# Router products behind the first up group of the second tile, rows turned into banks 2 and 3, places one block later

## The chip, the cores and the metric

One NeuronCore of a Trainium2 chip runs the program. The metric is the device time of one execution in microseconds; the median of the runs is given. Five engines work side by side, each through its own instructions in order: TensorE (PE; its weight loads are PEld), VectorE (DVE), ScalarE (ACT), GpSimd (POOL), and SyncE (SP), which issues transfers. They wait for each other through semaphores. TensorE writes its results into eight PSUM banks.

## What is computed

Input x has 64 x 128 tokens of width 256. The reference, cut to what matters:

```
x = x + norm_adj @ (layernorm(x) @ weight) + bias       # one 128 x 128 adj for each of 64 blocks
h = layernorm(x)
logits = h @ Wg + bg                                    # 8 experts
top_vals, top_idx = top_k(logits, 2); probs = softmax(top_vals)
for e in experts:                                       # as written: all experts, weight 0 if not chosen
    y += gate[:, e] * ((silu(h @ W1[e]) * (h @ W3[e])) @ W2[e])
x = x + y
```

W1 and W3 are 256 x 512, W2 is 512 x 256, for each of 8 experts.

## The kernel before

The kernel sends each token only to its two experts. It works in **groups** of 4 x 128 tokens (16 groups, `G` = 4) and in **expert tiles** of 256 rows of one expert (`TILE`; 71 tiles in all). Phase one makes, for a group: the graph product (`z`, `gnn`, lines 1271 to 1288), the residual h1 (line 851), the second layer norm, and its rows as two fp16 parts, a high one (ScalarE, line 685) and a low one (GpSimd, `low_parts`, line 520). TensorE then **turns** the rows (`turn_rows`, line 1302, 16 transposes into two banks, one bank for each half of the group, 8 each). ScalarE copies the first bank to SBUF (line 666), VectorE the second (`take_rows`, line 870). The **router** products (line 1320, 12 for each half) give logits in bank 4. VectorE's `route` (lines 876 to 903) takes the two best experts and the picks. TensorE's `picks_before` (lines 1328 to 1334) counts the picks that stand before each token. VectorE's `places` (lines 909 to 916) turns the counts into the places of the rows. GpSimd's `scatter` (line 548) writes each row of the group to DRAM into its two experts' regions: eight indirect transfers for a group.

An **expert tile** loads its rows turned (`load_tile`, SyncE, line 423). TensorE multiplies them in four **up groups** of 12 matmuls, one for each 128 of the 512 hidden columns (`hc` 0 to 3, line 1416), up group hc into bank hc. ScalarE makes silu (line 637), VectorE the product with the other side, `hid` (line 1131), ScalarE its high fp16 cast (line 627) and VectorE its low one (line 1117). The 24 **down** products (line 1387) of a tile come behind the up groups of the next tile. VectorE scales them to y (line 1150) with a gate (line 1142), and GpSimd adds y into the output with two indirect transfers (`add`, line 562). The `target` of a tile (line 1110) is the place of its rows; it waits until the adds of the tile before last have landed.

Groups 0 to 5 are done ahead without tiles (steps 0 to 5, `lead_step`). From **step 6 to 15** each step n does the graph product of group n, then tile a = 2(n - 6), then the turning and routing of group n - 1, then tile b = a + 1, in which `picks_before` and `places` of group n - 1 stand as `midway`. Step 16 is the end step: two tiles and the routing of group 15, without a graph product. The order is written out by hand, for each engine in its own block. In steps 6 and 12, and after the end step, VectorE also works out a table of the next tiles. After that come the other 49 tiles, in a loop.

What stands around the change:

- TensorE, step n: z and gnn of group n; up groups of a; down of the tile before a; a wait for the first two hid of a (`hid_ready >= a * HC + 2`); `finish` (turn both halves into banks 0 and 1, then router of both halves); up groups 0 and 1 of b; `picks_before`; up groups 2 and 3 of b; down of a.
- VectorE, step n: tile a; target of a; its half of the rows; y of the tile before a; gate of a; `route`; tile b with `places` ahead of hid 2; target of b; y of a; gate of b.
- GpSimd, step n: low parts of group n - 1; add of the tile before a; `note`; scatters of group n - 1; add of a. The first scatter waits for `places_ready`.

Each half of `turn_rows` waits for the low parts of its two blocks (`low_ready`); the router waits for `rows_taken` of its half.

Of the kernel before, what the change touches and what calls it, by code (L numbers as in the profile page):

```python
# [41 lines left out]
def build(nc, x, adj, gnn_w, gnn_b, wg, bg, w1, w3, w2, out):  # L42
# [14 lines left out]
    HC = HID // P  # L57
# [13 lines left out]
    LEAD = 5  # L71
# [27 lines left out]
    with ExitStack() as ctx:  # L99
# [242 lines left out]

        def turn_bank(n, half):

            return bank[LEAD_TURN[half] if n < LEAD else half]

        def scattered_rows(engine, groups):

# [447 lines left out]
        def _(dve):  # L796
# [312 lines left out]
                    dve.wait_ge(y_added, adds_before(i - 1))  # L1109
                nc.vector.tensor_copy(target[:, par, 0:parts(i)], staged[:, par, 0:parts(i)]).then_inc(target_ready, 1)  # L1110

            def tile(i, par, midway=lambda: None, before_y=lambda: None):

                def low(hc):
                    dve.wait_ge(hid_high, i * HC + hc + 1)
                    s = slice(0, width(i))
                    nc.vector.tensor_tensor(hh[:, par, 1, hc, s], hid[:, hc, s], hh[:, par, 0, hc, s],  # L1117
                                            ALU.subtract).then_inc(hid_low, 1)

                read_meta(i, par)  # L1120
                for hc in range(HC):

                    if hc == 1 and is_last(i):
                        scale_y(i - 1, 1 - par)
                    if hc == 2:
                        midway()
                    dve.wait_ge(silu_ready, i * HC + hc + 1)
                    if not is_first(i):

                        dve.wait_ge(hid_low, (i - 1) * HC + hc + 1)  # L1130
                    nc.vector.scalar_tensor_tensor(hid[:, hc, 0:width(i)], bank[hc][:, TILE:TILE + width(i)],  # L1131
                                                   up_scale[:, 0:1], silu[:, hc % 2, 0:width(i)], ALU.mult, ALU.mult
                                                   ).then_inc(hid_ready, 1)
                    if hc >= 1:
                        low(hc - 1)
                low(HC - 1)
                take_target(i, par)
                before_y()
                if not is_first(i) and not is_last(i):
                    scale_y(i - 1, 1 - par)  # L1140
                dve.wait_ge(tanh_ready, i + 1)
                nc.vector.tensor_scalar(gate[:, par, 0:parts(i)], tanh[:, par, 0:parts(i)], 1.0, y_scale[:, 0:1], ALU.add, ALU.mult
                                        ).then_inc(gate_ready, 1)
# [73 lines left out]
            def step(n, par, kind):  # L1217
                if kind == "end":
                    tile(*early(n, par, 0), before_y=lambda: take_rows(n - 1))
                    route(n - 1, 1 - par)  # L1220
                    tile(*early(n, par, 1), midway=lambda: places(n - 1, 1 - par))
                elif kind == "tiles":
                    first_of_kind = is_first(n, LEAD + 2)
                    if first_of_kind:
                        low_weights(5)
                    residual(n, par, range(0, 2))
                    if not first_of_kind:
                        inverse(n - 1, 1, std2_ready, norm2_ready)
                    if n + 1 < NG:
                        statistics1(n + 1, 1 - par)  # L1230
                    if first_of_kind:
                        places(n - 2, par)
                        low_weights(6)
                    residual(n, par, range(2, G))
                    if first_of_kind:
                        low_weights(7)
                    if n + 1 < NG:
                        inverse(n + 1, 0, std1_ready, norm1_ready)
                    tile(*early(n, par, 0), before_y=lambda: take_rows(n - 1))
                    route(n - 1, 1 - par)  # L1240
                    if n == NG - 1:
                        inverse(n, 1, std2_ready, norm2_ready)
                    tile(*early(n, par, 1), midway=lambda: places(n - 1, 1 - par))
                elif n == LEAD:
                    last_lead_step(n, par)
                else:
                    lead_step(n, par)
# [7 lines left out]
        def _(pe):  # L1255
# [134 lines left out]
                                                  stop=(hc == HC - 1 and j == len(terms) - 1))  # L1390
                mm.then_inc(down_ready, 1)

            def tile(i, par, w=None, h1_taken=None, midway=lambda: None):


                if is_last(i):
# [7 lines left out]
                for hc in range(HC):  # L1404
                    if not is_first(i):

                        pe.wait_ge(hid_ready, (i - 1) * HC + hc + 1)
                    if hc == 2:
                        midway()
                    if hc == 2 and h1_taken is not None:  # L1410

                        pe.wait_ge(h1_done, h1_taken)
# [10 lines left out]

            def finish(n, par):

                turn_rows(n, par, 0)
                turn_rows(n, par, 1)
                router(n, 0)
                router(n, 1)

# [13 lines left out]
            def step(n, par, kind):  # L1444
                if kind == "end":
# [2 lines left out]
                    tile(a, a_par)  # L1448
                    w = weights_of(b)

                    pe.wait_ge(hid_ready, a * HC + 2)
                    finish(n - 1, 1 - par)
                    tile(b, b_par, w, midway=lambda: picks_before(n - 1, 1 - par))
                    counts(NG, len(ENDS) + 1)
                elif kind == "tiles":
                    a, a_par = early(n, par, 0)
# [12 lines left out]
                    tile(a, a_par, w, (n + 1) * G)  # L1469
                    w = weights_of(b)  # L1470

                    pe.wait_ge(hid_ready, a * HC + 2)
                    finish(n - 1, 1 - par)
                    tile(b, b_par, w, midway=lambda: picks_before(n - 1, 1 - par))

                    pe.wait_ge(hid_ready, b * HC + 2)
                else:
# [60 lines left out]
```

## Time and profile before

| what | value |
|---|---|
| median of 3 runs | 804.52 us (804.26 to 807.26) |
| profiled execution | 803.7 us, its span 801.9 us |
| TensorE busy | 718.7 us, 90% of the span |
| VectorE busy | 537.8 us, 67% |
| ScalarE busy | 415.3 us, 52% |
| GpSimd busy | 403.7 us, 50% |
| mean granted TensorE clock | 0.961 of full speed |
| steps 6 to 16 | from 129.6 to 404.7 us |

The profiled execution's own time is 1.8 us longer than its span, which counts from the first to the last instruction. In the timelines a row is the start in us, the length in us, the engine, the line, the operation, what it writes and reads, how many instructions were merged, and in brackets the idle time ahead of it with what ended it. Matmuls overlap in the pipeline, so the start of one row to the start of the next is what a group costs TensorE. A row "<-issue" names no engine as what ended the idle time.

### The profile page before, as it was taken

To read this page: it belongs to the slowest core of one execution; us is meant where nothing else is said; L and a number is where in the kernel's file an instruction comes from. 1 tells how busy PE (TensorE), PEld (TensorE's weight loads), DVE (VectorE), ACT (ScalarE), POOL (GpSimd) and SP (SyncE) were. 2 spreads that over 40 slices of the span, in tenths; PEclk is the share of its full clock that TensorE was granted. 3 is DMA by queue.
4 is the path that set the end of the run, shared out by engine and by line. 5 is a ranking of instruction groups with operands and counts; after the bars stand their busy time and mean duration, and the time that the engine had idled before them with its cause. 6 is when DMAs were issued, how large, how long until landed. Compare 5 with 4: busy or idle time off the path is not lost.

```text
span 801.9 us, 22611 instructions
## 1 busy us (share of the span) xinstructions
PE 718.7 (90%) x6559; PEld 619.7 (77%) x6561; DVE 537.8 (67%) x1946; ACT 415.3 (52%) x1007; POOL 403.7 (50%) x419
## 2 busy tenths in 40 slices
PE   4986455999999999999999999999999999999972
PEld 3875334788887887888788888888888888888962
DVE  4678896778777877687886656556565655656542
ACT  3767793566675766677524434343443434444431
POOL 2267342766676667566665534343443434343332
PEclk9998767899999999999999999999999999999997
DMA  8983152365554656354465555453535445353431
GB/s 283 373 323 109 65 134 74 119 125 128 149 134 96 134 127 140 85 109 102 82 122 129 112 93 75 62 80 57 81 55 78 67 66 75 57 77 56 66 48 20
DMA packets 146562, 87.52 MB, mean 109 GB/s; under 512 B 97585, under 2 KB 138162, under 8 KB 146482
## 3 DMA queue, kind: packets, MB, share of 16 engines
q1 hardware_dynamic: 120306, 50.54, 26.5%
q0 software_dynamic: 26176, 35.94, 24.4%
q8 instruction: 47, 0.77, 0.4%
q14 instruction: 33, 0.27, 0.1%
HBM read 21.88 MB, written 46.47 MB: 85 GB/s over the span
## 4 chain that ended last, share of the span: by engine, by line
DMA 25%; issue 16%; PE 11%; DVE 10%; POOL 4%; ACT 1%; POOLq 1%; DVEq 0%; ACTq 0%
DMA out_dram<-y,target 25%; PE bank L1416 6%; DVE y L1150 5%; POOL out_dram L562 3%; PE bank L1387 3%; PE bank L1288 1%; POOL routed L548 1%; DVE shared L1117 1%; DVE shared L1131 1%; PE bank L1271 1%; PE bank L1320 0%; ACT rows_t L666 0%; DVE stats L832 0%; POOL rows L520 0%; DVE h L851 0%
## 5 line engine op out<-in xcount | busy, mean ns | idle before, releaser
L1416 PE MATMUL bank<-xt,weights 128*128 128x256 f16 (+1 forms) x3408 | 383.1, 271 | 11.1 <-DVE weights L971 9.9
L1416 PEld LDWEIGHTS bank<-xt,weights 128*128 x3408 | 327.5, 98 | 54.3 <-issue 13.1
L562 POOL DMA_INDIRECT out_dram<-y,target x138 | 215.9, 1565 | 270.6 <-DVE y L1150 233.1
L637 ACT ACTIVATE silu<-bank,silu_scale 128x256 f32<-128x256 f32 (+1 forms) x284 | 131.9, 465 | 172.3 <-PE bank L1416 127.7
L1387 PE MATMUL bank<-weights,shared 128*128 x1656 | 192.9, 273 | 4.8 <-DVE shared L1117 1.8
L1387 PEld LDWEIGHTS bank<-weights,shared 128*128 128x128 f16 x1656 | 160.3, 98 | 27.6 <-issue 8.5
L627 ACT CAST shared<-shared 128x256 f16<-128x256 f32 (+1 forms) x284 | 111.8, 394 | 114.9 <-DVE shared L1131 114.6
L548 POOL DMA_INDIRECT routed<-rows,slot_index x128 | 128.4, 1003 | 57.5 <-issue 56.9
L1131 DVE SCALAR_TENSOR_TENSOR shared<-bank,up_scale,silu 128x256 f32<-128x256 f32 (+1 forms) x284 | 129.6, 473 | 22.4 <-ACT silu L637 20.2
L1117 DVE TENSOR_TENSOR shared<-shared 128x256 f16<-128x256 f32 (+1 forms) x284 | 132.9, 468 | 15.7 <-ACT shared L627 3.4
L1110 DVE CAST target<-staged 128x2 uint32<-128x2 int32 (+1 forms) x71 | 12.0, 169 | 136.0 <-DMA out_dram<-y,target 135.9
L1288 PE MATMUL bank<-gw_sb,zt 128*128 128x256 f32 x256 | 77.5, 428 | 0.0
L520 POOL TENSOR_TENSOR rows<-xn,rows 128x256 f16<-128x256 f32 x64 | 47.2, 941 | 57.0 <-ACT rows L685 56.9
L1150 DVE TENSOR_SCALAR y<-bank,gate 128x256 f32<-128x256 f32 x138 | 60.5, 478 | 8.3 <-PE bank L1387 7.9
L1288 PEld LDWEIGHTS bank<-gw_sb,zt 128*128 128x128 f32 x256 | 46.2, 201 | 12.6 <-issue 1.6
L658 ACT COPY zt<-bank 128x256 f32<-128x256 f32 x64 | 23.4, 367 | 45.6 <-PE bank L1271 44.6
L1271 PE MATMUL bank<-adj_t,xn 128*128 128x128 f32 x256 | 40.4, 295 | 6.9 <-ACT xn L619 6.8
L1271 PEld LDWEIGHTS bank<-adj_t,xn 128*128 128x128 f32 x256 | 38.6, 209 | 9.7 <-ACT xn L619 3.7
L851 DVE TENSOR_TENSOR h<-bank,xg 128x256 f32<-128x256 f32 x56 | 22.9, 415 | 27.2 <-PE bank L1288 27.2
L676 ACT ACTIVATE xn<-h,shift,inv_std 128x256 f32<-128x256 f32 x64 | 35.5, 594 | 9.8 <-DVE shift L841 9.8
L1320 PE MATMUL bank<-wg,rows_t 128*128 128x8 f16 x384 | 13.3, 167 | 27.8 <-ACT rows_t L666 20.5
L1320 PEld LDWEIGHTS bank<-wg,rows_t 128*128 128x128 f16 x384 | 11.3, 97 | 31.2 <-ACT rows_t L666 23.4
(166 smaller groups left out, 542.9 us busy)
## 6 DMA issues: line engine op xcount, KB each, us to landing
weights<-in_L_ffn_W_dram SPq DMA_DIRECT2D x24, 512.0 KB, 9.4
out_dram<-h SPq DMA_DIRECT2D x16, 512.0 KB, 3.7
xg<-in_x_dram SPq DMA_DIRECT2D x14, 512.0 KB, 5.3
out_dram<-y,target POOLq DMA_INDIRECT x138
routed<-pad_rows SPq DMA_DIRECT2D x8, 264.0 KB, 3.1
routed<-rows,slot_index POOLq DMA_INDIRECT x128, 2.5
xt<-routed SPq DMA_TRANSPOSE x71
xr<-routed SPq DMA_DIRECT2D x67, 8.0 KB
```

Of the source, the lines that this page charges most:

```text
L520: nc.gpsimd.tensor_tensor(rows16[:, n % ROWS, t, D:2 * D], xn2[:, par, t, :], rows16[:, n % ROWS, t, 0:D], ALU.subtract).then_inc(low_read ...
L548: pool.indirect_dma_start(routed, bass.IndirectOffsetOnAxis(ap=slot_index[:, n % ROWS, k, t:t + 1], axis=0), rows[:, n % ROWS, t, :], None ...
L562: pool.indirect_dma_start(out, bass.IndirectOffsetOnAxis(ap=target[:, par, c:c + 1], axis=0), y[:, par, c, :], None, compute_op=ALU.add).t ...
L627: nc.scalar.copy(hh[:, par, 0, hc, 0:width(i)], hid[:, hc, 0:width(i)]).then_inc(hid_high, 1)
L637: nc.scalar.activation(silu[:, hc % 2, 0:width(i)], bank[hc][:, 0:width(i)], ACT.Silu, scale=silu_scale[:, 0:1]).then_inc(silu_ready, 1)
L1117: nc.vector.tensor_tensor(hh[:, par, 1, hc, s], hid[:, hc, s], hh[:, par, 0, hc, s], ALU.subtract).then_inc(hid_low, 1)
L1131: nc.vector.scalar_tensor_tensor(hid[:, hc, 0:width(i)], bank[hc][:, TILE:TILE + width(i)], up_scale[:, 0:1], silu[:, hc % 2, 0:width(i)], ...
L1150: scaled = nc.vector.tensor_scalar(y[:, par, c, :], y_bank(i, par, c), gate[:, par, c:c + 1], None, ALU.mult)
L1271: mm = nc.tensor.matmul(bank[t % 2][:, c * P:(c + 1) * P], xn[:, par, t, c * P:(c + 1) * P], adj_t[:, :], start=True, stop=True)
L1288: mm = nc.tensor.matmul(o, zt[:, t % 2, c * P:(c + 1) * P], gw_sb[:, c, :], start=False, stop=(c == KC - 1))
L1387: mm = nc.tensor.matmul(y_bank(i, par, c), hh[:, par, a, hc, c * P:(c + 1) * P], halves[:, bass.ds(w + ((4 + b) * PIECE + hc * D), D)], st ...
L1416: mm = nc.tensor.matmul(bank[hc][:, side * TILE:side * TILE + width(i)], halves[:, bass.ds(w + ((2 * side + a) * PIECE + k * HID + hc * P) ...
```

## The change

Three things move, in steps 6 to 16; nothing is added or left out.

1. `turn_bank`: from group 5 on the rows are turned into banks 2 and 3 instead of 0 and 1. TensorE therefore waits for all four hid of tile a ahead of the transposes instead of the first two.
2. The transposes stay between the tiles, but the router products (`finish`, now only those) go ahead of up group 1 of tile b, behind its up group 0. `picks_before` goes ahead of up group 3 instead of up group 2.
3. VectorE's `places` goes ahead of hid 3 instead of hid 2.

```diff
@@ turn_bank
-            return bank[LEAD_TURN[half] if n < LEAD else half]
+            return bank[LEAD_TURN[half] if n < LEAD else 2 + half]
@@ VectorE, tile
-            def tile(i, par, midway=lambda: None, before_y=lambda: None):
+            def tile(i, par, late=lambda: None, before_y=lambda: None):
...
-                    if hc == 2:
-                        midway()
+                    if hc == HC - 1:
+                        late()
                     dve.wait_ge(silu_ready, i * HC + hc + 1)
@@ VectorE, step (both kinds)
-                    tile(*early(n, par, 1), midway=lambda: places(n - 1, 1 - par))
+                    tile(*early(n, par, 1), late=lambda: places(n - 1, 1 - par))
@@ TensorE, tile
-            def tile(i, par, w=None, h1_taken=None, midway=lambda: None):
+            def tile(i, par, w=None, h1_taken=None, ahead_of={}):
...
-                    if hc == 2:
-                        midway()
+                    if hc in ahead_of:
+                        ahead_of[hc]()
@@ TensorE, finish
             def finish(n, par):
 
-                turn_rows(n, par, 0)
-                turn_rows(n, par, 1)
                 router(n, 0)
                 router(n, 1)
@@ TensorE, step (both kinds)
-                    pe.wait_ge(hid_ready, a * HC + 2)
-                    finish(n - 1, 1 - par)
-                    tile(b, b_par, w, midway=lambda: picks_before(n - 1, 1 - par))
+                    pe.wait_ge(hid_ready, (a + 1) * HC)
+                    turn_rows(n - 1, 1 - par, 0)
+                    turn_rows(n - 1, 1 - par, 1)
+                    tile(b, b_par, w, ahead_of={1: lambda: finish(n - 1, 1 - par),
+                                                HC - 1: lambda: picks_before(n - 1, 1 - par)})
```

On TensorE, between the tiles of step 6, before: L1302 are the transposes, L1320 the router products, L1416 the up groups (an ISA row sets an address of the weights).

```order
L1368 TENSOR_LOAD tile_weights
L1368 ISA x2
L1302 MATMUL bank<-ident,rows 128x128 x16
L1320 MATMUL bank<-wg,rows_t 128x8 x24
L1416 ISA
L1416 MATMUL bank<-xt,weights 128x256 x2
```

The same place after; left out are the rest of the 12 matmuls of up group 0.

```order
L1368 TENSOR_LOAD tile_weights
L1368 ISA x2
L1302 MATMUL bank<-ident,rows 128x128 x16
L1416 ISA
L1416 MATMUL bank<-xt,weights 128x256 x2
...
L1416 MATMUL bank<-xt,weights 128x256
L1320 MATMUL bank<-wg,rows_t 128x8 x24
L1416 ISA
```

An up group now stands between the transposes and the router products.

On VectorE, in tile b of step 6, before: L1131 are the hid products, L1117 the low casts, L909 to L916 are `places`.

```order
L1131 SCALAR_TENSOR_TENSOR shared<-bank,up_scale,silu 128x256 x2
L1117 TENSOR_TENSOR shared<-shared 128x256
L909 TENSOR_TENSOR place<-bank,region_of 128x32
L912 TENSOR_TENSOR place_of<-onehot,place 128x64
L914 TENSOR_REDUCE slot_of<-place_of 128x8
L916 CAST slot_index<-slot_of 128x8
L1131 SCALAR_TENSOR_TENSOR shared<-bank,up_scale,silu 128x256
```

The same place after.

```order
L1131 SCALAR_TENSOR_TENSOR shared<-bank,up_scale,silu 128x256 x2
L1117 TENSOR_TENSOR shared<-shared 128x256
L1131 SCALAR_TENSOR_TENSOR shared<-bank,up_scale,silu 128x256
L1117 TENSOR_TENSOR shared<-shared 128x256
L909 TENSOR_TENSOR place<-bank,region_of 128x32
L912 TENSOR_TENSOR place_of<-onehot,place 128x64
L914 TENSOR_REDUCE slot_of<-place_of 128x8
L916 CAST slot_index<-slot_of 128x8
L1131 SCALAR_TENSOR_TENSOR shared<-bank,up_scale,silu 128x256
```

One hid product and one low cast now stand ahead of `places`. The orders on ScalarE, GpSimd and SyncE are as before.

## Rows read from the trace of the kernel before

**Rows 1.** Timeline of PE, step 8 and the next transposes; columns as told above.

```profile
192.03 1.06 PE L1302 MATMUL bank<-ident,rows 128*128 128x128 f16 x16
193.74 0.76 PE L1320 MATMUL bank<-wg,rows_t 128*128 128x8 f16 x24 [0.66 <-ACT rows_t L666]
194.36 2.78 PE L1416 MATMUL bank<-xt,weights 128*128 128x256 f16 x24
...
203.81 1.13 PE L1288 MATMUL bank<-gw_sb,zt 128*128 128x256 f32 x4
...
217.34 1.06 PE L1302 MATMUL bank<-ident,rows 128*128 128x128 f16 x16
```

**Rows 2.** Timeline of DVE, step 8, around the turning of the rows and in tile b.

```profile
191.69 0.47 DVE L1131 SCALAR_TENSOR_TENSOR shared<-bank,up_scale,silu 128x256 f32<-128x256 f32 x1
...
193.12 0.69 DVE L870 COPY rows_t<-bank 128x1024 f16<-128x1024 f16 x1
...
194.64 0.24 DVE L876 SCALAR_TENSOR_TENSOR logits<-bank,logit_scale,bg_sb 128x32 f32<-128x32 f32 x1
...
197.48 0.88 DVE L1131 SCALAR_TENSOR_TENSOR shared<-bank,up_scale,silu 128x256 f32<-128x256 f32 x2
...
199.51 0.17 DVE L916 CAST slot_index<-slot_of 128x8 uint32<-128x8 f32 x1
...
202.78 0.88 DVE L1150 TENSOR_SCALAR y<-bank,gate 128x256 f32<-128x256 f32 x2 [0.69 <-PE bank L1387]
```

**Rows 3.** Timeline of ACT, step 8, in tile b.

```profile
198.00 0.40 ACT L627 CAST shared<-shared 128x256 f16<-128x256 f32 x1 [0.34 <-DVE shared L1131]
...
198.81 0.45 ACT L637 ACTIVATE silu<-bank,silu_scale 128x256 f32<-128x256 f32 x1
```

**Rows 4.** Timeline of POOL, from the scatters of step 8 to the low parts of step 9.

```profile
200.52 1.06 POOL L548 DMA_INDIRECT routed<-rows,slot_index  x1 [0.71 <-issue]
...
212.68 1.57 POOL L562 DMA_INDIRECT out_dram<-y,target  x1 [0.30 <-issue]
213.70 3.32 POOL L520 TENSOR_TENSOR rows<-xn,rows 128x256 f16<-128x256 f32 x4
```

**Rows 5.** Timelines of POOL and PE, low parts and transposes of steps 7, 12 and 15.

```profile
162.43 3.51 POOL L520 TENSOR_TENSOR rows<-xn,rows 128x256 f16<-128x256 f32 x4
...
166.63 1.06 PE L1302 MATMUL bank<-ident,rows 128*128 128x128 f16 x16
...
290.37 3.63 POOL L520 TENSOR_TENSOR rows<-xn,rows 128x256 f16<-128x256 f32 x4
...
293.72 1.06 PE L1302 MATMUL bank<-ident,rows 128*128 128x128 f16 x16
...
370.40 3.13 POOL L520 TENSOR_TENSOR rows<-xn,rows 128x256 f16<-128x256 f32 x4
...
374.04 1.06 PE L1302 MATMUL bank<-ident,rows 128*128 128x128 f16 x16
```

**Rows 6.** Timeline of all engines in the end step, around its transposes.

```profile
390.92 4.01 DVE L1117 TENSOR_TENSOR shared<-shared 128x256 f16<-128x256 f32 x2
...
391.53 3.11 POOL L520 TENSOR_TENSOR rows<-xn,rows 128x256 f16<-128x256 f32 x4
...
393.54 0.61 PE L1302 MATMUL bank<-ident,rows 128*128 128x128 f16 x8 [0.95 <-POOL rows L520]
...
394.69 0.62 PE L1302 MATMUL bank<-ident,rows 128*128 128x128 f16 x8 [0.54 <-POOL rows L520]
394.85 0.15 DVE L1110 CAST target<-staged 128x2 uint32<-128x2 int32 x1
```

**Rows 7.** Timeline of DVE, step 12, ahead of its copy of the rows.

```profile
295.25 0.17 DVE L1110 CAST target<-staged 128x2 uint32<-128x2 int32 x1 [0.96 <-DMA out_dram<-y,target]
```

**Rows 8.** Timeline of PE, graph products of step 7.

```profile
154.75 0.26 PE L1286 MATMUL bank<-bias,ones 3*128 3x256 bf16 x1 [1.71 <-DVE h L851]
...
156.59 2.08 PE L1288 MATMUL bank<-gw_sb,zt 128*128 128x256 f32 x4
```

More of the change, by code:

```diff
@@ L1242, in step @@
                         inverse(n, 1, std2_ready, norm2_ready)
-                    tile(*early(n, par, 1), midway=lambda: places(n - 1, 1 - par))
+                    tile(*early(n, par, 1), late=lambda: places(n - 1, 1 - par))
                 elif n == LEAD:
@@ L1470, in step @@
                     w = weights_of(b)
-                    pe.wait_ge(hid_ready, a * HC + 2)
-                    finish(n - 1, 1 - par)
-                    tile(b, b_par, w, midway=lambda: picks_before(n - 1, 1 - par))
+                    pe.wait_ge(hid_ready, (a + 1) * HC)
+                    turn_rows(n - 1, 1 - par, 0)
+                    turn_rows(n - 1, 1 - par, 1)
+                    tile(b, b_par, w, ahead_of={1: lambda: finish(n - 1, 1 - par),
+                                                HC - 1: lambda: picks_before(n - 1, 1 - par)})
                     pe.wait_ge(hid_ready, b * HC + 2)
```

## The prediction, made before the changed kernel was run

> **What bounds the kernel now.** I read first the TensorE timeline of one middle step. Step 8 turns the rows of group 7 between its two expert tiles a and b: 16 transposes start at 192.03, the router products at 193.74 after 0.66 us of idle that ended with ScalarE's copy of the rows, and the first up groups of tile b at 194.36 [rows 1]. The next transposes start at 217.34, so a step is 25.31 us, and nothing else in it is idle on TensorE. It looks like a kernel bound by TensorE with one hole a step, and the change fills that hole.
>
> Second, I asked what feeds the transposes. They need the low halves of the rows, which GpSimd computes. Its timeline [rows 4] is a closed block: the first scatter of group 7 starts at 200.52; eight scatters, the two transfers that add tile a (the second at 212.68) and the four low parts (213.70, 3.32 long) follow with nothing but issue time between, and end at 217.02. That is 16.50 us. The second half of the transposes, which needs the fourth low part, starts at T = 217.34 + 0.45 = 217.79 (8 of 16 transposes; 1.06 less one of 0.22, over 15, is 0.056 each). The slack is 0.77 us. So a second loop runs almost as long as TensorE's: transposes, router, route, picks, places, scatters, low parts, transposes.
>
> When does the block start? VectorE's last instruction of places ends at 199.51 + 0.17 = 199.68 [rows 2] and the scatter starts 0.84 later. I take places as what releases it.
>
> **The change part by part.** All offsets are from T, the start of the second half of the transposes; in step 8 T = 192.03 + 0.45 = 192.48.
>
> *Removed: the hole.* From 192.03 to the router is 1.71 us; 16 transposes take 16 x 0.056 = 0.90 of that (I count 0.86 as saved, since the pipeline's end overlaps). An up group of 12 matmuls is 12 x (2.78 - 0.27) / 23 = 1.31 us [rows 1] and now stands there. ScalarE's copy is ready 1.71 after the first transpose, VectorE's (193.12, 0.69) at 193.81 [rows 2], 1.33 after T; the router's second half comes to it at T + 0.45 + 1.31 + 0.31 = 2.07. Both waits are covered. TensorE's own path becomes 25.31 - 0.86 = 24.45 us.
>
> *Added: a later gate for the transposes.* They wait for all four hid blocks of tile a. The fourth is 191.69 + 0.47 = 192.16 [rows 2], 0.13 us after the transposes started, so it costs 0 to 0.2 us; I take 0, since the second half waits longer for GpSimd, below.
>
> *Moved: the router by one up group.* The logits start on VectorE at 194.64 [rows 2], T + 2.16. Now the router ends at T + 0.45 + 1.31 + 0.62 + 0.14 = 2.52, the logits start at about 2.55: 0.39 later. TensorE reaches the picks two up groups after the router as before, so nothing changes there.
>
> *Moved: places from the third to the fourth place in tile b.* From the logits to the first hid is 197.48 - 194.64 = 2.84 us, and to the end of places 199.68 - 194.64 = 5.04. Now the third hid and the second low cast stand ahead. The third hid needs ScalarE's third silu, and that is in a chain: cast at 198.00, silu at 198.81 to 199.26 [rows 3], the first of them 0.52 after the first hid starts, and the silu ends 1.26 after that cast starts. So the third silu ends 2.84 + 0.52 + 1.26 = 4.62 after the logits, the third hid runs at 4.66, the low cast at 5.06, places from about 5.41 for its 0.90 us: 6.31 in place of 5.04, 1.27 later. If the silu were never waited for, it would be the 0.8 us that hid and low cast take. Together with the router, places ends 1.66 us later (0.39 + 1.27), bounds 1.2 and 1.7.
>
> *What that does to GpSimd's loop.* Its pass is now: T to logits 2.55, logits to the end of places 6.31, release 0.84, block 16.4 to 16.5, release of the transposes 0.05 (the end step shows it, below). That is 26.2 us, against TensorE's 24.45 and the 25.31 of before. So the hole moves: GpSimd becomes the bound, and each pass costs the 1.66 less the slack that it finds, plus 0.05. Eight passes are of this kind: into steps 8, 9, 10, 11, 12, 14, 15 and 16. Six of them find a slack of 0.75 to 1.0: 0.77 into step 9, and 374.04 + 0.45 less 370.40 + 3.13, 0.96, into step 15, the last of the six [rows 5]. They pay about 0.8 each: 4.8. The pass into step 12 has little: the low parts end at 290.37 + 3.63 = 294.00, the transposes' second half starts at 293.72 + 0.45 = 294.17 [rows 5], so it pays 1.55. The pass into the end step has none: TensorE already waits 0.95 and 0.54 us for GpSimd [rows 6], so it pays 1.65. Sum 8.0.
>
> *Where it is cheaper.* Into step 7 GpSimd's block is full with the scatters of two groups and doesn't wait for places; its low parts end at 162.43 + 3.51 = 165.94, and the transposes' second half at 166.63 + 0.45 = 167.08 [rows 5] can come forward by up to 1.1 us. TensorE's wait for VectorE in step 7 (1.71, at 154.75 [rows 8]) follows a tile whose products all come earlier, so I take the whole 1.1. Out of step 12 VectorE's tables set the pace; y of tile a waits for the down products at 202.78 in step 8 [rows 2], T + 10.3, and VectorE is now free at about 10.25: no loss, and the 0.96 us that it lost there to the wait of [rows 7] partly goes, so -0.5. The end step's router waits go: -0.2 after VectorE's tables. Sum of these -1.8.
>
> 8.0 - 1.8 = +6.2, say +6 us. The profiled execution took 803.7 (span 801.9); the median of the runs is 804.52, 0.8 above. I put the sum on the median: **810.5**.
>
> *VectorE beside GpSimd's low parts.* The low parts move later against tile a, onto its last two low casts. In the end step, where it already is so, two casts take 4.01 (390.92), where two hid products of the same size take 0.88 at 197.48 [rows 2], until the low parts (391.53, 3.11) are done, and these are not longer for it [rows 6]; VectorE is then just in time for the rows (target at 394.85). The Trainium skill, SBUF — State Buffer, section "SBUF: two separate sides", calls the port pair of the two an exclusive lock, taken by whoever starts first, for the whole instruction. By that the casts could slip in between two low parts and lengthen the block by 2 x 0.4 = 0.8 us a pass, an estimate of about +6 more over eight passes; by the row it is 0. The row decides, the sum holds 0.
>
> **The rivals.** *The hole is simply filled (faster).* If the block on GpSimd doesn't start later than the slack allows, TensorE keeps its 0.86 a step: eleven steps give -9, that is 795. For it: the trace names "issue" ahead of the scatter, not places. Against it: the scatter starts 0.84 after places, and to keep the whole gain places would have to end at most 0.77 - 0.86, below zero, later. It decides at a delay of places under 0.1 us.
>
> *Half the delay (no change).* If the third hid never waits for silu, the delay is 1.2; a pass pays 0.45 less, eight passes 3.7 less: +2.5, 807. For it: the silu of the second block would be done early. Against: the silu of [rows 3] ends 1.26 after the cast that waits for the first hid, and both stay in that order.
>
> *More than the sum (slower still).* The target of tile a stands on VectorE ahead of its copy of the rows, and waits for the add of the tile before last, which GpSimd issues behind the eight scatters. In the step of [rows 7] it held VectorE until 295.25, T + 1.1. The block comes 1.7 to 2.5 us later against TensorE, so this can hold in every pass. If the landing takes as long as in that step it adds 0.7 a pass: +12, 816. Against: in the end step, with the same lateness but less other traffic, the target came 0.16 after T. It also holds the clock's case: after a wait of 1.71 TensorE's products at 156.59 took 2.08 for four [rows 8], where they take 1.13 at 203.81 [rows 1], the 1.2 GHz level in place of 2.4. TensorE will now stand idle for 1.7 us a step. But split as 0.95 and 0.54 in the end step that brought no fall [rows 6], and the new idle is split the same way. With a fall each time 1 to 1.5 us a pass come on top, 820 and over.
>
> **How the numbers follow.** The main case 0.5, its own range 807.5 to 813.5; more than the sum 0.2; half the delay 0.17; the filled hole 0.13. A measurement of this kernel tells 0.5% (4 us) from no change, so the line lies at 808.5. Slower holds the second case and most of the first: 0.64; within 0.5%: 0.23; faster 0.13. The range 801 to 818 leaves out the filled hole and the highest clock cases.
>
> **What would show it.** Right: the wait of the router products for ScalarE is gone; the transposes wait for GpSimd's low parts, in two pieces, 1.5 us a step from step 9 on; the first scatter starts near T + 9.7 in place of 8.05; a middle step is 26.2. Wrong: no wait of the transposes and steps of 24.5 (the filled hole); target held by the transfer past T + 1 (more than the sum); a granted clock of half in the first up groups of tile b (the clock). If the third hid starts right behind the first low cast, half the delay.

## The result and the profile after

| | before | changed |
|---|---|---|
| median of 4 runs | 804.5 us (804.26 to 807.26) | 817.94 us (814.52 to 819.73) |
| profiled execution, its span | 803.7, 801.9 us | 819.15, 817.4 us |
| TensorE busy | 718.7 us, 90% | 722.6 us, 88% |
| VectorE busy | 537.8 us, 67% | 530.6 us, 65% |
| GpSimd busy | 403.7 us, 50% | 408.0 us, 50% |

The changed kernel takes 1.0139 times as long as the one before, with a 95% interval of 1.0111 to 1.0167. That is 11.2 us (8.9 to 13.4) more; the medians themselves lie 13.4 apart. I had forecast 6 us. From the page of the kernel after:

```profile
span 817.4 us, 22612 instructions
...
PE 722.6 (88%) x6560; PEld 621.3 (76%) x6561; DVE 530.6 (65%) x1946; ACT 416.8 (51%) x1007; POOL 408.0 (50%) x419
```

The time went into idle time of TensorE. The waits of PE for another engine, from 130 to 410 us; columns are the engine and line that wait, for whom, us in total, how often, the longest wait:

```profile
PE bank L1302 <- POOL rows L520: 16.1, 18, 3.0
```

The transposes (L1302) wait for GpSimd's low parts (L520), 16.1 us in all. What the change was aimed at is gone: the router products (L1320), which waited 0.66 for ScalarE in [rows 1], have no wait for ScalarE left, and one of 0.4 for VectorE in all steps together. The timeline of PE, steps 8 to 12 and the end step:

```profile
194.48 0.61 PE L1302 MATMUL bank<-ident,rows 128*128 128x128 f16 x8 [1.30 <-POOL rows L520]
195.63 0.83 PE L1302 MATMUL bank<-ident,rows 128*128 128x128 f16 x8 [0.54 <-POOL rows L520]
198.81 0.82 PE L1320 MATMUL bank<-wg,rows_t 128*128 128x8 f16 x24
...
275.95 0.61 PE L1302 MATMUL bank<-ident,rows 128*128 128x128 f16 x8 [0.77 <-POOL rows L520]
277.29 0.62 PE L1302 MATMUL bank<-ident,rows 128*128 128x128 f16 x8 [0.73 <-POOL rows L520]
279.06 0.75 PE L1320 MATMUL bank<-wg,rows_t 128*128 128x8 f16 x24
...
302.54 0.61 PE L1302 MATMUL bank<-ident,rows 128*128 128x128 f16 x8 [0.83 <-POOL rows L520]
303.88 0.62 PE L1302 MATMUL bank<-ident,rows 128*128 128x128 f16 x8 [0.73 <-POOL rows L520]
...
406.32 0.61 PE L1302 MATMUL bank<-ident,rows 128*128 128x128 f16 x8 [3.02 <-POOL rows L520]
```

The second of each pair starts at T; where the 16 transposes stand in one row, T is 0.45 behind its start, as in the prediction. From T = 277.29 to T = 303.88 the pass of step 11 is 26.59 us, in two waits of 1.56 together; it was 25.38 before. Who is late can be followed on the other two engines. VectorE in the same step:

```profile
279.84 0.25 DVE L876 SCALAR_TENSOR_TENSOR logits<-bank,logit_scale,bg_sb 128x32 f32<-128x32 f32 x1
...
284.59 0.48 DVE L1131 SCALAR_TENSOR_TENSOR shared<-bank,up_scale,silu 128x256 f32<-128x256 f32 x1 [0.44 <-ACT silu L637]
...
286.05 0.17 DVE L916 CAST slot_index<-slot_of 128x8 uint32<-128x8 f32 x1
...
300.94 1.75 DVE L1117 TENSOR_TENSOR shared<-shared 128x256 f16<-128x256 f32 x2
```

And GpSimd's block, which answers to [rows 4]:

```profile
287.05 1.06 POOL L548 DMA_INDIRECT routed<-rows,slot_index  x1 [2.18 <-issue]
...
299.29 1.57 POOL L562 DMA_INDIRECT out_dram<-y,target  x1 [0.30 <-issue]
300.31 3.51 POOL L520 TENSOR_TENSOR rows<-xn,rows 128x256 f16<-128x256 f32 x4
```

The logits start at T + 2.55, the third hid waits 0.44 for its silu, places end at 286.22 = T + 8.93, the first scatter starts at T + 9.76, the low parts end at 303.82, and 0.06 later the transposes go on. That is the closed loop; the experiments test whether it is the bound.

The passes of both profiled executions, from T to T, and what the prediction's working gives for each (the forecast -0.5 out of step 12 is the pass into 13):

| pass into step | before | changed | difference | predicted |
|---|---|---|---|---|
| 8 | 25.40 | 26.86 | +1.46 | +0.8 |
| 9 | 25.31 | 27.55 | +2.24 | +0.8 |
| 10 | 25.32 | 27.31 | +1.99 | +0.8 |
| 11 | 25.68 | 26.80 | +1.12 | +0.8 |
| 12 | 25.38 | 26.59 | +1.21 | +1.55 |
| 13 | 29.62 | 28.80 | -0.82 | -0.5 |
| 14 | 25.39 | 26.51 | +1.12 | +0.8 |
| 15 | 25.31 | 26.67 | +1.36 | +0.8 |
| 16, the end step | 20.20 | 21.61 | +1.41 | +1.65 |

With -1.09 in step 7 and +1.05 behind the end step's transposes steps 6 to 16, from the first expert tile to the end of the end step, are 11.05 us longer: 287.04 in place of 275.99. Another 2.78 us arose ahead of them, in code that the change doesn't touch, and about 1.7 behind them. In the second trace of the changed kernel (`e10_changed_again`) the same stretch is 285.99, 10.0 longer.

### The profile page after: what moved, and what is told of

Its sections match the earlier page's. It is cut to its first block, busy times and chain, and to the rows that moved or that the text cites. A ratio compares the mean times of both kernels' runs of the same rounds, so it can differ in the third digit from the quotient of the medians.

```text
span 817.4 us, 22612 instructions
## 1 busy us (share of the span) xinstructions
PE 722.6 (88%) x6560; PEld 621.3 (76%) x6561; DVE 530.6 (65%) x1946; ACT 416.8 (51%) x1007; POOL 408.0 (50%) x419
## 4 chain that ended last, share of the span: by engine, by line
DMA 26%; issue 23%; DVE 17%; POOL 17%; PE 8%; SPq 3%; ACT 3%; POOLq 1%; DVEq 1%; ACTq 0%
DMA out_dram<-y,target 25%; POOL routed L548 8%; POOL out_dram L562 5%; DVE y L1150 4%; PE bank L1416 4%; POOL rows L520 3%; DVE weights L971 3%; SPq L394 3%; PE bank L1288 2%; DMA out_dram<-h 1%; DVE shared L1131 1%; PE bank L1387 1%; DVE top_index L889 1%; PE bank L1320 1%; PE bank L1302 1%
## 5 line engine op out<-in xcount | busy, mean ns | idle before, releaser
L1416 PE MATMUL bank<-xt,weights 128*128 128x256 f16 (+1 forms) x3408 | 386.3, 272 | 11.3 <-DVE weights L971 9.9
L1416 PEld LDWEIGHTS bank<-xt,weights 128*128 x3408 | 327.5, 99 | 54.9 <-issue 13.4
L1131 DVE SCALAR_TENSOR_TENSOR shared<-bank,up_scale,silu 128x256 f32<-128x256 f32 (+1 forms) x284 | 129.5, 473 | 31.7 <-ACT silu L637 30.1
L1117 DVE TENSOR_TENSOR shared<-shared 128x256 f16<-128x256 f32 (+1 forms) x284 | 124.7, 441 | 13.7 <-ACT shared L627 0.7
L520 POOL TENSOR_TENSOR rows<-xn,rows 128x256 f16<-128x256 f32 x64 | 49.6, 1102 | 54.6 <-ACT rows L685 54.5
L1302 PE MATMUL bank<-ident,rows 128*128 128x128 f16 x256 | 19.9, 229 | 17.2 <-POOL rows L520 16.1
L1302 PEld LDWEIGHTS bank<-ident,rows 128*128 128x128 f16 x256 | 16.2, 102 | 21.6 <-issue 12.0
```

Source lines behind the costliest of these rows:

```text
L520: nc.gpsimd.tensor_tensor(rows16[:, n % ROWS, t, D:2 * D], xn2[:, par, t, :], rows16[:, n % ROWS, t, 0:D], ALU.subtract).then_inc(low_read ...
L1416: mm = nc.tensor.matmul(bank[hc][:, side * TILE:side * TILE + width(i)], halves[:, bass.ds(w + ((2 * side + a) * PIECE + k * HID + hc * P) ...
```

## The experiments

These kernels were run in three further groups, each on one chip with its own runs of the kernel before (medians 809.4, 807.5 and 807.0 us, where the first result has 804.5). So totals of different groups are compared by their ratios. The ratio of the record is worked out over all runs of both kernels; it differs from the quotient of the two medians by up to 0.3%. A diff is to be read against the kernel that the text names.

### Which of the parts costs: places, or the banks with their gate

Places back to the third hid, all else as changed:

```diff
-                    if hc == HC - 1:
+                    if hc == 2:
                         late()
```

> The changed kernel with only VectorE's places moved back ahead of hid 2; router products and counts of picks stay where the change put them. Theory 1 (GpSimd's loop with the late places as its start): places ends at T + 7.6 instead of T + 8.9, the first scatter starts at T + 8.4 to 8.5, a middle step falls from 26.6 to 24.9 to 25.3 us, total 800 to 805. Rival (TensorE's new idle and the clock, or the router's later place, cost the time): steps stay near 26.5, total 813 to 818. Rival (the target that waits for the adds' landing is the bound): steps of 25.6 and more, total 806 to 812.

Measured: 808.6 us against 809.42, ratio 1.0001 (0.9981 to 1.0020). Taking places back gives back the whole loss (the total that I expected, 800 to 805, is 0.994 to 1.001 of 804.5), and with it the transposes wait for GpSimd 9.2 us in place of 16.1. Places end at T + 7.6 in place of T + 8.9. The middle passes are 25.4 to 26.0 (27.2 behind a fall of the clock), though, where I had expected 24.9 to 25.3, so the filled hole gains nothing: the delay of the router (0.39) and low parts that run longer (3.52 to 3.71, before 3.11 to 3.32 in most steps) take up GpSimd's slack, and TensorE waits where ScalarE's wait had been. The target is not what holds the pace there: from step 8 on the logits start at T + 2.54 to 2.56 in every step.

The other half alone, on the kernel before: only the banks and the gate.

```diff
-            return bank[LEAD_TURN[half] if n < LEAD else half]
+            return bank[LEAD_TURN[half] if n < LEAD else 2 + half]
...
-                    pe.wait_ge(hid_ready, a * HC + 2)
+                    pe.wait_ge(hid_ready, (a + 1) * HC)
```

> The kernel before with only the banks changed: rows turned into banks 2 and 3, and with it the wait for all four hid of tile a; router, picks and places stay. Theory 1: the later gate costs 0.1 to 0.2 us a step where TensorE is the bound, total 804.5 to 806.5. Rival (the gate costs what it cost in step 6 of the changed kernel, 0.9 us, in every step): total 812 to 815.

Measured: 809.8, ratio 1.0014 (0.9995 to 1.0032). The later gate costs at most 0.3% in this order of the work: passes of 25.6 to 25.8, and a total as expected.

Only the late places, on the kernel before:

```diff
-                    if hc == 2:
+                    if hc == HC - 1:
                         midway()
```

> The kernel before with only the counts of picks ahead of up group 3 and places ahead of hid 3; banks and router stay. Theory 1: places ends 1.27 us later, the slack of 0.8 us is used up, a middle step goes from 25.3 to 25.8 or, with low parts of 3.5 us, 26.1; total 808 to 811. Rival (late places alone are covered, the loss comes from the router's move): within 1 us of the kernel before.

Measured: 818.69, ratio 1.0120 (1.0086 to 1.0154). The delay of places alone makes nearly the whole loss, with banks 0 and 1 and the router in its old place. It is more than the 1.004 to 1.008 that I had expected (808 to 811 of 804.5): in its trace the target also came late, and the granted clock fell five times. VectorE in step 8:

```profile
196.54 0.17 DVE L1110 CAST target<-staged 128x2 uint32<-128x2 int32 x1 [1.97 <-DMA out_dram<-y,target]
196.64 0.69 DVE L870 COPY rows_t<-bank 128x1024 f16<-128x1024 f16 x1
...
198.16 0.24 DVE L876 SCALAR_TENSOR_TENSOR logits<-bank,logit_scale,bg_sb 128x32 f32<-128x32 f32 x1
```

T is 195.14 there. The target is held by the landing of the add to T + 1.40, and the logits start at T + 3.02 where they start at T + 2.16 when nothing holds it. Steps 10 and 11 show the same. So the rival that I called more than the sum is a real mechanism, in three steps of eleven here. That this loss is nearly as large as that of the whole change is in part chance, since the two traces differ in such falls and holds.

### Is GpSimd's block the bound, and can the changed order have its gain

If it is, then taking work out of the block must show at once. Of the eight scatters the last two (the last 128 tokens) go behind the next group's low parts; the amount of work is the same.

```diff
-                    scatter(n - 1, 1 - par, range(G) if n + 1 < NG else [0, 1])
+                    scatter(n - 1, 1 - par, range(3) if n + 1 < NG else [0, 1])
...
+                    scatter(n - 2, par, [3])
                     add(i - 1)
```

> The changed kernel, with GpSimd's scatters of a group's last 128 tokens (2 of 8) moved behind the low parts of the next group, ahead of the next add. Theory 1: GpSimd's block between the first scatter and the last low part loses 2.5 us, TensorE is the bound again, a middle step is 24.5 to 24.8 us, the transposes wait no more, total 794 to 799. Rival (GpSimd's block is not the bound): steps stay near 26.6, total 813 to 818.

Measured: 802.88 us against 809.42, ratio 0.9918 (0.9893 to 0.9942): 2.2% less than the changed kernel's 1.0139 in one edit that leaves TensorE's and VectorE's code as it was. The PE timeline of its steps 8 and 9:

```profile
189.74 1.06 PE L1303 MATMUL bank<-ident,rows 128*128 128x128 f16 x16
191.94 0.75 PE L1321 MATMUL bank<-wg,rows_t 128*128 128x8 f16 x24
...
214.37 1.06 PE L1303 MATMUL bank<-ident,rows 128*128 128x128 f16 x16
```

And its GpSimd:

```profile
199.86 1.06 POOL L548 DMA_INDIRECT routed<-rows,slot_index  x1 [2.13 <-issue]
...
210.54 3.52 POOL L520 TENSOR_TENSOR rows<-xn,rows 128x256 f16<-128x256 f32 x4
214.22 1.12 POOL L548 DMA_INDIRECT routed<-rows,slot_index  x1 [0.17 <-issue]
```

The low parts end at 214.06, ahead of the transposes that start at 214.37; these transposes have no wait (for the fourth hid they wait 1.08 us in step 6 and 0.2 in steps 7 and 11), and the pass is 24.63 us; the middle ones are 24.6 to 24.8, but 25.4 into step 11. The prediction's value for TensorE's own path was 24.45. The ratio is what was expected (794 to 799 of 804.5 is 0.987 to 0.993). In the end step, which this edit does not relieve, TensorE still waits 3.17 us for the low parts.

The same edit on the kernel before:

> The kernel before with the scatters of a group's last 128 tokens moved behind the next group's low parts. Theory 1: TensorE is the bound in the kernel before and GpSimd has 0.8 us of slack, so 2.5 us more slack buys nothing: steps of 25.3, total within 1 us of the kernel before (ratio 0.998 to 1.001). Rival (GpSimd's loop already sets the pace there): a gain of 4 us and more, 0.995 or less.

Measured: 808.38 against 807.48, ratio 1.0013 (0.9994 to 1.0031). Before the change the block had slack, so relief on GpSimd is worth nothing that can be measured; it pays only together with the filled hole. This pair tells the bound of each kernel: TensorE before, GpSimd's loop after.

Both, the relief and places back at the third hid:

> The changed kernel with the split scatter and with places back ahead of hid 2. Theory 1: once GpSimd's block is 2.5 us shorter, the lateness of places costs nothing in the middle steps (24.6 to 24.8, as with the split alone, which gave 0.992); only the end step, where TensorE waited 3.2 us for GpSimd, gets 1.3 us or, if the clock then stays up, 2.9 us shorter: 0.988 to 0.991. Rival (places costs by itself, on VectorE or ScalarE): a gain over the split alone of 6 us and more, 0.985 or less.

Measured: 804.4 against 807.48, ratio 0.9969 (0.9940 to 0.9998). My theory (0.988 to 0.991) missed, and so did the rival. It gains less than the relief alone, though GpSimd starts earlier: the intervals just touch (0.9940 here, 0.9942 there), but most middle passes of the trace are 25.6 to 26.2 where they were 24.6 to 24.8. VectorE, GpSimd and TensorE in step 8:

```profile
186.47 1.75 DVE L1099 TENSOR_SCALAR own<-xr,tile_expert 128x2 f32<-128x2 f32 x1
186.90 1.89 POOL L520 TENSOR_TENSOR rows<-xn,rows 128x256 f16<-128x256 f32 x2
188.74 0.87 DVE L1132 SCALAR_TENSOR_TENSOR shared<-bank,up_scale,silu 128x256 f32<-128x256 f32 x2
...
192.76 0.48 DVE L1132 SCALAR_TENSOR_TENSOR shared<-bank,up_scale,silu 128x256 f32<-128x256 f32 x1 [0.85 <-ACT silu L638]
193.30 1.07 PE L1303 MATMUL bank<-ident,rows 128*128 128x128 f16 x16 [1.29 <-DVE shared L1132]
```

The low parts now come so early that they meet the start of tile a. A small instruction of VectorE (`own`, 128x2, 0.22 us in the kernel after) takes 1.75 there; in step 11 it is the next one (`margin`, also 128x2), with 1.74. All four hid of tile a come later, and the gate of the transposes, which cost little in the second experiment, holds TensorE 0.8 to 1.4 us in most steps. The hole is back under another name. That the small instruction is what makes the hid late is read from the trace; no run takes it away by itself.

### The end step, the banks, and the best order

The changed kernel waits longest in the end step, 3.02 us: TensorE's own part of that pass is shorter, so GpSimd's loop stands out further. On top of the relief, the scatters of the last two groups are spread over the end step and the four tiles behind it:

```diff
-                    scatter(n - 1, 1 - par, range(3) if n + 1 < NG else [0, 1])
+                    if n + 1 < NG:
+                        scatter(n - 1, 1 - par, range(3))
+                    else:
+                        note(n - 1, 1 - par)
...
-                    scatter(n - 2, par, [2, 3])
+                    scatter(n - 2, par, [0, 1], with_note=False)
                     add(*early(n, par, 0))
-                    scatter(n - 1, 1 - par, [0])
+                    scatter(n - 2, par, [2, 3])
...
-            last_rows = {INTERLEAVED + t - 1: lambda t=t: scatter(NG - 1, (NG - 1) % 2, [t]) for t in range(1, G)}
+            last_rows = {INTERLEAVED + t: lambda t=t: scatter(NG - 1, (NG - 1) % 2, [t]) for t in range(G)}
```

> The changed kernel with the split scatter, and with the scatters of groups 14 and 15 spread over the end step and the first four tiles of the loop, so that only one add and the low parts stand on GpSimd ahead of the last transposes. Theory 1: the 3.2 us wait in the end step falls to 1 us or less and the fall of the clock behind it (1.6 us) goes: 3.5 to 5 us less than the split alone, 0.986 to 0.988. Rival (the end step is paced by something else, ScalarE's casts or the landing of the adds): no more than 1 us less than the split alone.

Measured: 800.05 against 807.48, ratio 0.9905 (0.9873 to 0.9936). The wait of the end step is 0.73 and 0.55 now, and its pass 19.27 us in place of 21.61; the clock does not fall behind it. But the total missed what I expected (0.986 to 0.988): against the relief alone, 0.9918 (0.9893 to 0.9942), the intervals overlap, and the difference of 1 us is what the rival allowed. In the single traces steps 6 to 16 are 3.7 us shorter than with the relief alone. So the end step is mended, but a gain in the total is not shown.

The changed kernel once more, beside these:

> The changed kernel once more, beside the others of this call. It measured 1.0139 of the kernel before. If the undone parts add up (places alone 1.012, banks alone 1.001), it stands at 1.011 to 1.016 here too. Middle steps of 26.5 to 26.9 us without a fall of the clock, 27.5 with one.

Measured: 817.97 against 807.48, ratio 1.0139 (1.0087 to 1.0191), the first result again. The passes into steps 9 to 12 are 26.4 to 26.9, and the one behind a fall of the clock is 28.18.

Turned into banks 1 and 2 the transposes need only the third hid of tile a. This gate with the relief and places at the third hid:

```diff
-            return bank[LEAD_TURN[half] if n < LEAD else 2 + half]
+            return bank[LEAD_TURN[half] if n < LEAD else 1 + half]
...
-                    pe.wait_ge(hid_ready, (a + 1) * HC)
+                    pe.wait_ge(hid_ready, a * HC + 3)
```

> The kernel with split scatter and places back (0.997, its transposes waited 0.8 to 1.4 us for the fourth hid of tile a in most steps), with the rows turned into banks 1 and 2 instead of 2 and 3 and the gate at the third hid. Theory 1: GpSimd's early low parts hold up VectorE's small preparation of tile a, so the fourth hid comes too late for the gate; with the gate at the third hid the wait goes, steps of 26.0 fall to 24.6 to 24.9, ratio 0.983 to 0.989. Rival (VectorE itself is late and holds the rows or the logits, the gate only showed it): steps stay above 25.6, ratio 0.993 to 0.998.

Measured: 801.64 against 806.97, ratio 0.9945 (0.9926 to 0.9964). The wait at the gate is gone, but the middle passes are 24.7 to 25.9: in five steps the transposes now wait 0.64 to 0.76 for the low parts, so part of the wait only moved. The ratio lies in the range of the rival (0.993 to 0.998) and not in that of my theory, and its interval overlaps that of the same order with banks 2 and 3, 0.9969 (0.9940 to 0.9998). Why the low parts come late there I did not settle.

The same gate with the relief and the spread end, places late:

> The kernel with split scatter and the spread end (0.9905), with banks 1 and 2 and the gate at the third hid. Theory 1: only the waits for the fourth hid go (1.1 us in step 6, 0.2 in two others): 1 us less, ratio 0.988 to 0.991. Rival (the gate costs in every step): 3 us less and more, 0.987 or less.

Measured: 795.59 against 806.97, ratio 0.9876 (0.9841 to 0.9911). This is the lowest median of all, 1.2% below the kernel before and 2.6% below the changed one by the ratios. The ratio lies between my theory (0.988 to 0.991) and the rival (0.987 or less), and its interval holds both, so the run does not decide between them. The PE timeline, steps 8 and 9:

```profile
188.62 1.06 PE L1307 MATMUL bank<-ident,rows 128*128 128x128 f16 x16
190.82 0.75 PE L1325 MATMUL bank<-wg,rows_t 128*128 128x8 f16 x24
...
213.33 1.06 PE L1307 MATMUL bank<-ident,rows 128*128 128x128 f16 x16
```

And the banks and the gate alone, on the changed kernel:

> The changed kernel with banks 1 and 2 and the gate at the third hid, nothing else. Theory 1: GpSimd's loop sets the pace, the earlier gate buys nothing in the middle steps, at most 1 us at step 6 and 13: ratio 1.011 to 1.015. Rival (the later gate is what makes the changed kernel slow): 1.006 or less.

Measured: 814.99 against 806.97, ratio 1.0109 (1.0092 to 1.0125), where the changed kernel has 1.0139 (1.0111 to 1.0167). The intervals overlap, so the gate is worth between nothing and about 0.5%; the second experiment allowed at most 0.3%.

### All traces side by side

Steps 6 to 16 of each profiled execution, from the start of the first expert tile to the end of the end step. One execution each, so a fall of the clock (1.4 to 1.8 us) more or less is in them by chance.

| kernel | steps 6 to 16, us |
|---|---|
| before | 275.99 |
| changed; once more | 287.04; 285.99 |
| places back | 276.17 |
| banks and gate alone | 276.72 |
| late places alone | 285.87 |
| relief | 270.38 |
| relief on the kernel before | 276.06 |
| relief, places back | 272.95 |
| relief, spread end | 266.64 |
| banks 1 and 2, on the changed kernel | 284.11 |
| banks 1 and 2, relief, places back | 270.07 |
| banks 1 and 2, relief, spread end | 263.41 |

## Why the prediction was right, and where it was short

Right are the direction, the engine that becomes the bound, and the path that leads there. The size is not: the median of 817.94 lies inside the stated range of 801 to 818 by 0.06 us, above the main case's own range (807.5 to 813.5), and nearest to the rival with more than the sum (816), to which I had given 0.2. That it stayed inside is luck. By the ratio the loss is 11.2 us against 6.

*What bounds the kernel: right.* The loop over picks, places, scatters and low parts became the bound, and the waits stand where they were said to: in front of the transposes, in two pieces, 1.56 us at the end of the pass of step 11. The first experiments undo and redo the delay, and the fourth and fifth take work out of the loop with and without it; no rival is left for the bound. The places were the releaser of the scatter although the trace says "issue": in steps 7 to 15 it starts 0.82 to 0.85 us after their last instruction in the kernel before, after, and in the first and third experiments alike, while places end anywhere from T + 7.2 to T + 11.2.

*The offsets: right to 0.1 us.* Logits at T + 2.55 as computed; places end at T + 8.93 in step 11 (8.86 computed), the scatter starts at T + 9.76 (9.7). Steps 8, 9, 10 and 15 are later than that: 8 and 9 by the clock and the target, below; in 10 and 15 places end at T + 9.2 and 9.5, as they were late in the kernel before too (T + 7.6 and 7.8, where most steps have 7.2). T of step 7 is 168.77 - 2.78 = 165.99 on the clock of the kernel before, which is 1.09 earlier (1.1 computed). The chain of silu, hid and cast came as worked out, and half the delay is ruled out. TensorE's path, 24.45 computed, shows as 24.63 as soon as GpSimd no longer holds it.

*The gate: right here, wrong as a general value.* In step 6 it did hold the transposes:

```profile
139.44 1.07 PE L1302 MATMUL bank<-ident,rows 128*128 128x128 f16 x16 [1.09 <-DVE shared L1131]
```

but step 7 waited for GpSimd anyway. In the other steps it is hidden behind GpSimd; with GpSimd relieved and places early it cost 0.8 to 1.4 a step.

*The length of the block: the mis-sized term.* This is the one that failed in nearly every pass, and that made a middle pass 26.5 to 26.9 where 26.2 was forecast. I took 16.4 to 16.5 us and nothing for VectorE's low casts, by the end step's row. In step 11 it is 303.82 - 287.05 = 16.77, because the low parts take 3.51 in place of 3.13: the last two low casts of tile a (300.94, 1.75 long for two, where two take 0.98 at 313.17) run beside them. By the Trainium skill, SBUF — State Buffer, section "SBUF: two separate sides", the engine that starts first holds the port pair for its whole instruction; from it I had estimated that two casts that slip in add 0.8 a pass. The trace agrees in that low parts beside casts take 0.4 longer (3.51 against 3.13), half of that estimate. The row of the end step [rows 6], from which I took 0, was the wrong one to carry over. Six of the eight passes have low parts of 3.51, about 2 us in all.

*The end step.* Its pass cost 1.41 (1.65 computed). The -0.2 behind it came out as +1.05, since the sum put the fall of the clock there, below, at nothing.

*The clock and the target: the rival took part.* In step 9 the add's landing held VectorE:

```profile
224.90 0.17 DVE L1110 CAST target<-staged 128x2 uint32<-128x2 int32 x1 [1.14 <-DMA out_dram<-y,target]
```

That is T + 1.72, and the logits came 0.78 later than computed. It did so once: in steps 7, 8 and 10 to 12 VectorE waited 1.8 to 2.4 us for the landing too, but the target was there by T + 0.76, and the logits were not later for it. In step 8 the granted clock fell to the 1.2 GHz level right behind the two waits. The stretches of step 8; columns are the stretch, its us, the busy us of PE, PEld, DVE, ACT and POOL with their instructions, the granted clock, the DMA share and GB/s:

```profile
196.00:197.00 1.00, 1.00 (x9) 0.81 (x7) 0.55 (x2) 0.14 (x1) 0.00 (x0) 0.50 0.00 0
197.00:198.00 1.00, 1.00 (x7) 0.69 (x6) 1.00 (x4) 0.00 (x0) 0.00 (x0) 0.50 0.00 0
198.00:199.00 1.00, 1.00 (x11) 0.75 (x10) 0.10 (x1) 0.00 (x0) 0.20 (x1) 0.50 0.00 0
199.00:200.00 1.00, 1.00 (x30) 0.95 (x27) 0.25 (x1) 0.90 (x2) 1.00 (x1) 0.85 0.00 0
```

The up group ahead of the router took about as long as two; the router came at T + 3.18 in place of 1.77, the logits at T + 4.03, and since the loop runs through them, the whole pass into step 9 is longer. It is the +2.24 of the table. The same fall came behind the 3.02 us wait of the end step (router at 410.85, T + 3.38), where it makes most of the +1.05. My sum put idle split in two pieces at no fall, from the end step of [rows 6]. The split did not protect: these were waits of 1.30 and 0.54.

*The sum.* Eight passes came to 11.9 instead of 8.0: 1.5 from the clock in step 8, 0.8 from the target in step 9, and the remaining 1.6 is the longer block (about 2) less small differences. With 1.25 more behind the end step's transposes and 0.3 less in step 12 this is 11.05 in place of 6.2. The median, 13.4 above, holds this and the parts outside the loop. Those are no cost of the change as far as the runs show: the first tile, after the same wait of 9.87 for the weights, started at 131.54 in this execution and at 128.76 in the one before, and between 129.2 and 132.4 in the others. So the mechanism and the direction were right, and the forecast was about half of the loss.

## What to carry to other kernels

When a hole on the busiest engine is to be filled, walk the loop through the other engines first and compare its length with what the pass will be without the hole: here 0.77 us of slack stood against 0.86 us of gain and 1.66 us of delay. If that loop is as long, take work out of it before anything else: a filled hole was worth nothing with the loop as it was (1.0001), relief of the loop was worth nothing with the hole (1.0013), and both together were worth 0.8% (0.9918), but only 0.3% with places back (0.9969). An estimate made of steady steps lies low here: the extras (a fall of the clock, a landing, VectorE's casts beside GpSimd's low parts) only lengthen a loop that has no slack left.

## What was not expected of the hardware

**Equal waits of TensorE differ in what the granted clock does.** In steps 6 to 16 of these traces the clock stood at the 1.2 GHz level for some 3.4 us at a time, each time behind a wait of TensorE (in the end step of the repeated changed kernel for 6.8). In step 7 the changed kernel waited 1.40 and 0.54 us and the clock stayed up; in its repetition it waited 1.38 and 0.54 there and the clock fell. PE at the start of step 13, after:

```profile
320.26 0.26 PE L1286 MATMUL bank<-bias,ones 3*128 3x256 bf16 x1 [2.24 <-DVE h L851]
...
321.73 1.67 PE L1288 MATMUL bank<-gw_sb,zt 128*128 128x256 f32 x4
323.19 6.59 PE L1416 MATMUL bank<-xt,weights 128*128 128x256 f16 x48
```

The same place in the fastest kernel:

```profile
304.31 0.26 PE L1291 MATMUL bank<-bias,ones 3*128 3x256 bf16 x1 [2.11 <-DVE h L856]
...
305.78 1.13 PE L1293 MATMUL bank<-gw_sb,zt 128*128 128x256 f32 x4
306.75 5.40 PE L1421 MATMUL bank<-xt,weights 128*128 128x256 f16 x48
```

After 2.24 us the clock fell and the pass into step 13 was 28.80; after 2.11 it did not, and it was 26.99. But 1.91 brought a fall there in the kernel before, and 2.12 none in the third experiment. From step 6 on the kernel before had three falls, the changed one three, the third experiment five, the fastest (banks 1 and 2, relief, spread end) none. So part of what separates single profiled executions is the clock, 1.4 to 1.8 us a fall where TensorE or the loop through it is the bound. What decides a fall stays open. So does how much of the fastest kernel's lead over the kernel with the spread end (0.9876 with 0.9841 to 0.9911 against 0.9905 with 0.9873 to 0.9936) is its gate: the intervals overlap, and in the traces that pass alone makes 1.76 us of it.

**A small instruction of VectorE can take as long as GpSimd's beside it.** `own` works on 128x2 and took 1.75 us beside GpSimd's low parts in place of 0.22, and beside them two low casts took from 1.41 (step 8, after) through 1.75 to 4.01 us ([rows 6]), in place of 0.98.
